# A fixed tile of pads ahead of each pair's rows, another order of SyncE's first writes, and node scatters over more tiles

**Profile.** One profiled execution on the slowest core, in us unless ns is written; L12 is line 12 of the kernel. 1 busy time (PEld: TensorE's weight loads), 2 busy tenths in 40 slices (PEclk: granted clock), 3 DMA queues, 4 the chain that ended last, 5 costly groups with the idle time before them and its releaser, 6 DMA issues.

```text
span 767.0 us, 27307 instructions
## 1 busy us (share of the span) xinstructions
PE 655.4 (85%) x9263; PEld 613.2 (80%) x9263; DVE 569.8 (74%) x1778; ACT 521.2 (68%) x1076; POOL 395.3 (52%) x504
## 2 busy tenths in 40 slices
PE   2869345799999989999678967799999999999994
PEld 1655144788999978989677866799999999999994
DVE  5588942898767698699488954578777777787873
ACT  3763664666666575677667555578888888888882
POOL 4167751137565233787753554445554545555552
PEclk9867557999999999999979999999999999999998
DMA  9984375976348938868836355785262334336160
GB/s 266 266 235 146 137 271 161 321 203 180 108 137 197 186 99 204 200 179 226 218 116 211 98 149 170 220 288 173 63 181 73 99 121 127 97 101 206 44 227 10
DMA packets 105442, 128.78 MB, mean 168 GB/s; under 512 B 26572, under 2 KB 82909, under 8 KB 105104
## 3 DMA queue, kind: packets, MB, share of 16 engines
q1 hardware_dynamic: 87248, 107.11, 48.5%
q0 software_dynamic: 16000, 20.61, 10.3%
q10 hardware_dynamic: 2112, 0.03, 0.2%
HBM read 206.52 MB, written 32.75 MB: 312 GB/s over the span
## 4 chain that ended last, share of the span: by engine, by line
PE 61%; DVE 15%; SPq 11%; issue 4%; DMA 3%; ACT 3%; POOL 1%; POOLq 0%; DVEq 0%; ACTq 0%
PE bank L1156 7%; PE bank L1155 7%; PE bank L1157 7%; PE bank L1171 7%; PE bank L1172 7%; PE bank L1170 7%; SPq L352 4%; PE bank L993 3%; PE bank L981 3%; DVE split_w L1646 2%; DVE stat L1281 2%; PE bank L1072 2%; PE bank L1166 2%; PE bank L936 2%; SPq L485 2%
## 5 line engine op out<-in xcount | busy, mean ns | idle before, releaser
L845 ACT ACTIVATE pay<-bank 128x512 f32<-128x512 f32 x312 | 187.4, 601 | 141.5 <-PE bank L1157 139.1
L667 POOL DMA_INDIRECT out<-pay x156 | 168.2, 1078 | 218.4 <-DVE pay L1641 115.1
L1646 DVE SCALAR_TENSOR_TENSOR split_w<-pay,split_w 128x512 f16<-128x512 f32 x312 | 213.1, 690 | 56.4 <-ACT split_w L850 51.9
L850 ACT ACTIVATE split_w<-pay 128x512 f16<-128x512 f32 x312 | 194.5, 624 | 0.0
L628 POOL DMA_INDIRECT pay_rows<-pay,slot x128 | 132.1, 1032 | 47.0 <-issue 36.9
L1155 PE MATMUL bank<-pay,stage 128*128 128x128 f16 x728 | 135.2, 221 | 9.0 <-DMA stage<-w_blocks 8.4
L1156 PE MATMUL bank<-pay,stage 128*128 128x128 f16 x728 | 135.6, 223 | 0.0
L1157 PE MATMUL bank<-pay,stage 128*128 128x128 f16 x728 | 134.8, 220 | 0.0
L1171 PE MATMUL bank<-stage,split_w 128*128 128x128 f16 x728 | 133.0, 221 | 0.0
L1170 PE MATMUL bank<-stage,split_w 128*128 128x128 f16 x728 | 132.9, 220 | 0.0
L1172 PE MATMUL bank<-stage,split_w 128*128 128x128 f16 x728 | 132.9, 220 | 0.0
(11 more groups left out here) (229 smaller groups left out, 1664.6 us busy)
## 6 DMA issues: line engine op xcount, KB each, us to landing
stage<-w_blocks SPq DMA_DIRECT2D x182, 544.0 KB
split_w<-w_blocks SPq DMA_DIRECT2D x130, 544.0 KB
pay<-pay_rows SPq DMA_DIRECT2D x158, 66.5 KB
w_blocks<-split_w SPq DMA_DIRECT2D x8, 512.0 KB
out<-pay POOLq DMA_INDIRECT x156, 2.5
stage<-in_L_ffn_W SPq DMA_DIRECT2D x1, 2048.0 KB
stage<-in_L_ffn_W SPq DMA_DIRECT2D x4, 512.0 KB, 10.5
pay_rows<-pay,slot POOLq DMA_INDIRECT x128, 3.1
```

The lines of the kernel that those rows point to most:

```text
L667: nc.gpsimd.indirect_dma_start(out=out_rows, out_offset=bass.IndirectOffsetOnAxis(ap=prow[s][:, TOKEN:TOKEN + 1].bitcast(I32), axis=0), in ...
L845: nc.scalar.activation(hid[v % 4], hid_bank[v % 3][:, :], ACT.Gelu, scale=1.0 / S4096).then_inc(gelu_ready, 1)
L850: nc.scalar.activation(hh[v % 4], hid[v % 4], ACT.Copy, scale=S64).then_inc(high_ready, 1)
L1646: V.scalar_tensor_tensor(out=hl[v % 4], in0=hid[v % 4], scalar=S64, in1=hh[v % 4], op0=ALU.mult, op1=ALU.subtract).then_inc(split_ready, 1)
```

**Starting point.**

| | before |
|---|---|
| time, median of 3 (lowest to highest) | 765.5 us (764.31 to 767.97) |
| the profiled execution's own time, its span | 768.71 us, 767.0 us |
| mean granted TensorE clock | 0.929 |
| PE, DVE, ACT, POOL busy | 655.4, 569.8, 521.2, 395.3 us |
| DMA | 128.78 MB, mean 168 GB/s |
| chain that ended last | PE 61%, DVE 15%, SPq 11%, issue 4%, DMA 3%, ACT 3%, POOL 1% |

**Reference program.**

```python
# x, adj: (128, 128, 128) float32
def _L0_gnn_ref(x, adj, W1, b1, W2, b2, fusion_w):   # five groups of nodes, all among the first 25
    norm_w = jax.nn.softmax(fusion_w)
    fused = jnp.zeros_like(x)
    for g, idx_list in enumerate(GROUPS):
        x_g, adj_g = x[:, idx, :], adj[:, idx][:, :, idx]
        h = _graph_conv(x_g, adj_g, W1[g], b1[g])        # relu(D^-1/2 (adj + 1) D^-1/2 (x W) + b)
        fused = fused.at[:, idx, :].add(norm_w[g] * _graph_conv(h, adj_g, W2[g], b2[g]))
    return fused

def _L0_ffn_ref(x, Wr, br, ln_g, ln_b, W1, b1, W2, b2):  # 16384 tokens of 128, E = 8 experts, H = 512
    probs = jax.nn.softmax(xt @ Wr + br, axis=-1)
    top_p, top_idx = jax.lax.top_k(probs, 2)
    weights = top_p / top_p.sum(axis=-1, keepdims=True)
    xn = (xt - mu) * jax.lax.rsqrt(var + 1e-05)
    xe = xn[None] * ln_g[:, None, :] + ln_b[:, None, :]
    h = gelu(jnp.einsum('end,edh->enh', xe, W1) + b1[:, None, :])
    y = jnp.einsum('enh,ehd->end', h, W2) + b2[:, None, :]
    return (weights * y[top two experts of the token]).sum()

x = x + _L0_gnn_ref(_layernorm(x), adj, ...)
x = x + _L0_ffn_ref(_layernorm(x), ...)
```

**Patch.** Each pair's region gets a fixed first tile of pads (128 rows), the tokens' slots begin at row 128, and the last tile of a pair ends at its count, so that its first rows repeat rows of the tile before or are pads. SyncE writes the fronts in four writes of seven pairs with fixed addresses in steps 13, 15, 17 and 21, in place of 28 with addresses from a register in steps 58 to 67. SyncE's order at the start is changed, the load of chunk 4 goes to ScalarE's queue, and the scatters of nodes are laid over more tiles. In the tiles of `SELF` VectorE normalises the rows and not GpSimd.

```diff
-SUM_AT = {19: 0, 27: 1, 31: 2, 35: 3, 39: 4}
+SUM_AT = {19: 0, 27: 1, 31: 2, 35: 3, 40: 4}
 NODES_AT = {7 + k: range(76 + 2 * k, 78 + 2 * k) for k in range(12)}
-NODES_AT.update({29 + k: range(100 + 3 * k, min(103 + 3 * k, 128)) for k in range(10)})
-NODES_AT.update({39 + k: range(15 + 2 * k, 17 + 2 * k) for k in range(5)})
-NODES_AT.update({END + 10 + k: range(3 * k // 2, min(3 * (k + 1) // 2, 15)) for k in range(10)})
-SELF = [t for t in NODES_AT if t >= 29]
-PADS_AT, PADS = END + 14, 3
+NODES_AT.update({29 + k: range(100 + 7 * k // 3, 100 + 7 * (k + 1) // 3) for k in range(12)})
+NODES_AT.update({43 + k: range(15 + k, 16 + k) for k in range(10)})
+NODES_AT.update({END + 10 + k: range(5 * k // 4, 5 * (k + 1) // 4) for k in range(12)})
+SELF = [*range(29, 43), *range(END + 10, END + 22)]
+PADS_AT = (13, 15, 17, 21)
...
             for e in range(E):
                 store_block(e)
-            sp.wait_ge(xn_done, 1)
-            for g in range(5):
-                write_x(g)
+            def write_pads(k):
+
+                n = PAIRS // len(PADS_AT)
+                front = pay_dram[0:DUMMY * 128, :].rearrange("(a r) c -> r a c", a=PAIRS)[0:128, k * n:(k + 1) * n, :]
+                rows = padding[:, :].rearrange("p (o c) -> p o c", o=1).to_broadcast([128, n, ROW])
+                sp.dma_start(front, rows).then_inc(pads_out, 16)
...
             sp.wait_ge(w_out, 16 * (E + 2))
             sp.wait_ge(table_ready, 1)
-            first_weights(0)
+            for t in range(SLOTS // 2):
+                first_weights(t)
+            sp.wait_ge(xn_done, 1)
+            for g in range(5):
+                write_x(g)
             sp.wait_ge(nt_done, 1)
             for g in range(5):
                 write_nt(g)
-            sp.wait_ge(xg_out, 16 * XG_PARTS)
-            sp.wait_ge(nt_out, 16 * 5)
-            load_pack(0)
-            load_pack(1)
             for c in range(GATE):
                 sp.wait_ge(rows_out[c], 16 * CHUNKS[c][1])
             for t in range(AHEAD):
...
-                if PADS_AT <= t and PADS * (t - PADS_AT) < PAIRS:
-                    if t == PADS_AT:
-                        sp.wait_ge(table_ready, len(STAGES))
-                    first = PADS * (t - PADS_AT)
-                    for r in load_values(padint[0:1, first:min(first + PADS, PAIRS)], mybir.EngineType.SP, DUMMY * 128 - 128):
-                        sp.dma_start(pay_dram[bass.ds(r, 128), :], padding[:, :]).then_inc(pads_out, 16)
+                if t in PADS_AT:
+                    write_pads(PADS_AT.index(t))
...
                 if t + AHEAD == PHASE:
-                    sp.wait_ge(pads_out, 16 * (PAIRS + 1))
+                    sp.wait_ge(pads_out, 16 * (len(PADS_AT) + 1))
                 place, a, b, new_a, new_b = load_step(t + AHEAD)
                 load_row(place, (t + AHEAD) % RING, (t + AHEAD) // RING if t + AHEAD >= RING else None)
-                if t + 1 < SLOTS // 2:
-                    first_weights(t + 1)
-                if t == SLOTS // 2 - 1:
-                    load_chunk(4)
+                if t == 1:
+                    sp.wait_ge(xg_out, 16 * XG_PARTS)
+                    sp.wait_ge(nt_out, 16 * 5)
+                    load_pack(0)
+                    load_pack(1)
...
@@ ScalarE, ahead of its loop
             act.wait_ge(in_gw, 16 * 5)
+            first, count = CHUNKS[EARLYC]
+            act.wait_ge(xg_out, 16 * XG_PARTS)
+            act.dma_start(pay[:, first:first + count, 0:D], x[:, first:first + count, :]).then_inc(in_chunk[EARLYC], 16)
...
@@ VectorE: slots, counts and the last table
-                V.tensor_scalar(small[:, 14, m], small[:, 13, m], float(REGION * 128), None, ALU.mult).then_inc(hot_ready, 1)
+                V.tensor_scalar(small[:, 14, m], small[:, 13, m], float(REGION * 128), 128.0, ALU.mult, ALU.add).then_inc(hot_ready, 1)
...
                 if g + 1 == len(STAGES):
-                    V.tensor_tensor(padint[:, :], b[0:1, 8:8 + PAIRS], padrow[:, 0, :], ALU.add)
+                    V.scalar_tensor_tensor(out=tcol[:, 3:4], in0=tcol[:, 2:3], scalar=128.0, in1=b[0:PAIRS, 0:1],
+                                           op0=ALU.mult, op1=ALU.add)
...
+                if g + 1 == len(STAGES):
+                    link(V.scalar_tensor_tensor(out=tiles, in0=b[0:1, 3 * n:4 * n], scalar=256.0 * DUMMY - 128.0, in1=tiles,
+                                                op0=ALU.add, op1=ALU.min))
```

More of the change, by code:

```diff
@@ L173, in build @@
         tcnt = sb("tcnt", [PAIRS, len(STAGES), 8])
-        tcol = sb("tcol", [PAIRS, 3])
+        tcol = sb("tcol", [PAIRS, 4])
         tint = sb("tint", [PAIRS, 2], I32)
@@ L178, in build @@
         steps = sb("steps", [1, TABLE, 5], I32)
-        padrow = sb("padrow", [1, 1, PAIRS])
-        padint = sb("padint", [1, PAIRS], I32)
         padding = sb("padding", [128, ROW])
@@ L596, in _ @@
                 (tline[:, FEW:FEW + MANY], [[1, MANY // SLOTS], [MANY // SLOTS, SLOTS]], 0, 0),
-                (tline[:, FEW + MANY:FEW + MANY + AHEAD], [[1, AHEAD]], MANY, 0), (vrow[:, 2, :], [[REGION, PAIRS]], -2 * DUMMY, 0),
-                (padrow[:, 0, :], [[REGION * 128, PAIRS]], 0, 0),
+                (tline[:, FEW + MANY:FEW + MANY + AHEAD], [[1, AHEAD]], MANY, 0), (vrow[:, 2, :], [[REGION, PAIRS]], 1 - 2 * DUMMY, 0),
             ):
@@ L1021, in count_pairs @@
                 last = nc.tensor.matmul(b[0:PAIRS, 0:1], seen[:, c + 1, :], ones16[:, 0:1], start=True, stop=True)
-                if g + 1 == len(STAGES):
-                    last = nc.tensor.matmul(b[0:1, 8:8 + PAIRS], ones16[:, 0:1], seen[:, c + 1, :], start=True, stop=True)
                 last.then_inc(cnt_ready, 1)
@@ L1037, in rows_of @@
                 pe.wait_ge(member_ready, g + 1)
-                for k in range(3):
-                    col = tcol[:, k:k + 1] if k < 2 else tcnt[:, g, 4:5]
+                for k in range(4 if g + 1 == len(STAGES) else 3):
+                    col = tcnt[:, g, 4:5] if k == 2 else tcol[:, k:k + 1]
                     last = nc.tensor.matmul(b[0:1, k * n:(k + 1) * n], col, inpair[:, 0:n], start=True, stop=True)
@@ L1513, in spread @@
                 if g == 0:
-                    V.tensor_copy(tcol[:, :], b[0:PAIRS, 1:4])
+                    V.tensor_copy(tcol[:, 0:3], b[0:PAIRS, 1:4])
                 link(V.tensor_copy(tcnt[:, g, 2:3], b[0:PAIRS, 0:1]))
```

**Effect.** Run time went down by 3.2%.

The kernel takes 742.05 us (median of 4 runs, 740.27 to 742.37) where before takes 764.94 us (median of 4, 764.31 to 767.97): a ratio of 0.9682, 95% interval 0.9639 to 0.9725, faster by 22.9 us between the medians.

The account below looks back on a forecast made before the run. The prediction took three stalls, not TensorE's work, to bound the kernel: 765.5 - 15 (pads) - 5 (node scatters) - 7 (start) = 738.5 us, so 739 us, with a range of 726 to 753 us.

Parts of the forecast that it names:

- the pads: SyncE's pad writes in steps 58 to 67, 5.2 us a step against 2.9 us: 19 us lost, 15 us taken as gained.
- the node scatters: GpSimd's four indirect writes a step in steps 29 to 38, 5.1 us a step; over 12 steps 4.2 us: 5 us gained.
- the start: SyncE's first writes and loads: weights about 8 us earlier, rows ahead of the packs' wait, bytes unchanged: 7 us gained.
- The wait for the table: Before the first pad write SyncE stood 8.5 us for the last table, needed there only for the pads' addresses.
- The repeated rows of the last tiles: Repeated rows in the last tiles add output writes, taken as nothing.
- The other side: Late packs stall ScalarE, and scatters up to step 65 hold the tiles before 72: 770 us; chance of slower 0.04.

**Why the prediction was right in its direction and total, and where its terms were off.**

The prediction was 739 us as the sum of three gains: 15 us from the pads, 5 us from the node scatters, 7 us from the start. The kernel took 742.05 us (before: 764.94), a gain of 22.9 us where the three terms add up to 27. Two of the terms were off, in opposite directions, so that the total came out nearer than its parts; that much of it is luck.

**The pads: right, and too small.** This is the main cause of the measured gain. Before, SyncE wrote 28 blocks of pads, three a step, at addresses from registers; after, it writes them in four DMAs, at fixed addresses and some 45 steps earlier. The prediction said that in steps 58 to 67 SyncE, with three pad writes and their register loads a step, needs 5.2 us for what TensorE finishes in 2.9 us, that it started them 8.5 us late because of a wait for the last table, and that 15 us would come back. With the pads' part of the change alone the kernel took 750.54 us where before took 767.54 us on the same chip, 17.0 us less, and tiles 56 to 72 went from 72.6 to 54.3 us, 18.3 us less. The 15 us were held low for what clock and DMA would keep. In the kernel after the clock kept nothing: from 450 to 500 us its mean was 0.90 of full speed (2.4 GHz; the lower level is 1.2) in the kernel before, with TensorE busy for 36.88 of 50 us, and 1.00 in the kernel after, with 48.02 us busy.

What made the pads dear was taken apart in runs. With the new scatters and the old pads, tiles 56 to 72 take 70.7 us. With the 28 writes at the same steps at fixed addresses, but still behind the wait for the table, they take 65.3 us: 5.4 us go with the register loads and computed addresses (the last tiles that end at the count and the new start change between these two kernels as well). Without the wait 61.3 us: 4.0 us. With the writes moved to steps 13 to 21, four in place of 28, 51.6 us: 9.7 us. Nothing was lost where they went: tiles 8 to 40 take 190.0 us before and after. Whether the 9.7 us are SyncE's issue time or the 1.9 MB that then pass beside the tile loads was not taken apart. For the issue time speaks that steps of SyncE with three fixed writes were 4.7 us apart, more than the 2.9 us of a tile, and that from 449 to 464 us the chain that ended last was SyncE's issues and register loads. That does not rule the bytes out: a group of three writes took from 1.4 to 2.5 us to issue, which bytes in flight may have made long, and a weight load issued at 479 us, behind the pads, stands in the chain with 8.7 us.

**The wait for the table: right only together with the writes.** The prediction counted the 8.5 us as part of the stall. Put back into the kernel after by itself, with SyncE standing 8.6 us, it costs nothing that can be measured (742.94 us, tiles 56 to 72 in 50.9 us). By its code SyncE can load weights some five tiles ahead, by estimate 14.6 us at 2.9 us a tile, and the wait lies inside. It cost 4.0 us only where the pad writes used up the same lead.

**The node scatters: right, also in size.** The prediction took 5 us for less GpSimd work a step in steps 29 to 40. With this part alone (the wider scatters, with a sum one step later and a new set of tiles that VectorE prepares) the kernel took 762.88 us where before took 767.54 us, 4.7 us less, and the stall at tiles 44 to 48 fell from 26.1 to 21.3 us. The backlog does not show while VectorE prepares the rows itself; it shows at the first tile whose rows GpSimd prepares again (tile 46 before, 45 after). Before, the longest wait of TensorE for prepared rows was 8.7 us, after 3.1 us.

**The start: wrong.** The prediction took 7 us because weights go out earlier (91.7 in place of 109.9 us) and the row loads pass the packs' wait. With the new order alone the kernel took 768.98 us where before took 767.54 us, a ratio of 1.0014 (0.9981 to 1.0047). The failed step is that the rows, once they pass ahead of the packs' wait in SyncE's queue, bring the tiles forward. The packs are the blocks of x and adjacency that the graph network loads, and VectorE's program works on the first two of them ahead of tile 0. With the new order alone GpSimd had the rows of tile 0 ready at 119.1 in place of 125.4 us, but VectorE stood until 127.45 us for the first pack, which it had before at 122.73 us: the pack's load stands behind the row loads now and was used 7.2 us after its issue in place of 3.3 us. So the first tile starts at 130.2 in place of 126.2 us, and what is won on the way from there to tile 8, 38.4 in place of 43.4 us, is lost again. The part ahead of all that the change touches ran 2.2 us earlier in this profile than in that of before (SyncE's fifth store of weight blocks stands at 71.80 and 73.97 us), so the rows are really 4.1 us earlier and tile 0 is 6.2 us later. The new row order with the packs' loads left first was not run.

The prediction had the weights 8 us earlier, and in the kernel after they went out at 91.7 in place of 109.9 us, 14.9 us earlier when that part is aligned; even so tile 8 was not earlier. It named the brake, that the bytes stay, and did not price it. With the new order alone, from 90 to 130 us, the writes of x land 12 us after issue where they took 5 to 7 us, and GpSimd's row scatters take 6.2 us where they took 3.1 us. By the Trainium skill, "DMA: Bandwidth & Descriptors", section "Issuing engines are not separate DMA queues", transfers started by ScalarE, SyncE or GpSimd run on the same 16 DMA engines and mix; the trace agrees: GpSimd's scatters became slower beside loads that SyncE had issued. How much of the pack's delay is its later place in the queue, how much the load of 1792 KB that ScalarE had in flight beside it, no run took apart.

**The repeated rows of the last tiles: right.** They were taken as nothing, and tiles 72 to 156, which hold them, take 245.1 us before and after.

**The other side.** The forecast feared that packs would be late, that ScalarE would stand for them, and that scatters up to step 65 would hold the tiles before 72. The packs were late, and it was VectorE that stood. The second is there, in little: tile 68, the first whose rows GpSimd prepares again after these scatters, starts 1.9 us late, as tile 67 takes 4.8 in place of 2.9 us.

**What to carry to other kernels.**

An engine that loads ahead has a lead, and its costs are free until the lead is used up: a wait of 8.6 us cost nothing alone and 4.0 us beside writes that used the same lead. So add up a queue's step time against the consumer's (here 5.2 against 2.9 us) before pricing one wait, and put side work where the queue has slack, at addresses that need no table. Before a load is moved ahead of another, read in which order the consuming engine takes them: here the rows were ready 4.1 us earlier, and VectorE still waited for the pack behind them. And two profiles should be aligned at the last point that the change cannot touch, here 3.3 us apart between the kernels before and after, before a small gain at the start is read from them.

**What the hardware showed that was not expected.**

- Five nt writes (18 to 312.5 KB) held SyncE's queue for 9.13 us behind six weight loads and eight writes of x, where they had taken 2.81 us; a row load takes 0.33 us to issue in the steady part. The issues were slow where much was in flight on the queue; that this is the cause is not shown.
- Three pad writes at fixed addresses took 1.4 to 2.5 us to issue, no less than the 1.4 us of most groups with computed ones. What the fixed addresses saved lies ahead of the writes, in the register loads: steps 4.7 us apart and not 5.2 us.
- The same stretch ahead of the change varied by 3.3 us between single profiles of two kernels that are equal there.
